# Softmax reciprocals for two tiles in one VectorE instruction, with all five engines' programs in a new order

## The chip, the cores and the metric

The kernel runs on all 8 cores of one Trainium2 chip. Each core has five engines that run programs of their own and meet at semaphores: TensorE (PE in the profile: matrix products and transposes), VectorE (DVE), ScalarE (ACT), GpSimd (POOL) and SyncE (SP, which here only issues transfers from HBM). The metric is the device time of the slowest core in microseconds (us). The cores work on different rows and never talk to each other, so that the slowest one alone sets the time. The profile is of one execution and, where nothing else is said, of its slowest core, core 2.

## The reference

One transformer layer on x of shape 2 x 512 x 512, in float32. With int4 codes held as int32, a weight is (code - 8) times a scale for each block of 128 inputs and each output column:

```python
q, k, v = layernorm(x) @ Wq, layernorm(x) @ Wk, layernorm(x) @ Wv   # 32 heads of q, 8 of k and v, 128 wide
q, k = rope(q), rope(k)                       # four q heads share a k and a v head
attn = softmax(q @ k.T / sqrt(128) + causal mask)
x = x + (attn @ v) @ Wo
x = x + (silu(rmsnorm(layernorm(x)) @ gate) * (rmsnorm(...) @ up)) @ down   # 1792 wide
```

## The kernel before, in words

Four cores share one batch. Each has all 512 tokens of it for keys and values and 128 of them, in four tiles of 32, as queries. Attention goes over 8 groups (g = 0 to 7), each with one k and v head and its four q heads. The four heads' 32 queries of a tile stand side by side, so that a score tile has 128 rows; tile n of a group sees (n + 1) x 128 keys. In the text a step is written name.part@group, as it stands in the kernel's tables: masked.3@0 is the step `masked` for tile 3 of group 0.

The steps of a group, with their engines and lines, are these.

- SP loads codes (`load`, L541), and for the output weights the scales too (L544). The FFN's weights come by L548, in four chunks of gate and up.
- POOL or ACT turn codes into float16 (`convert`, L427 and L425).
- PE multiplies (`project`, L970 for Q and L974 for K and V): four products K0 to K3, then Q0 to Q3, then V0 to V3, one for each block of 128 inputs. The products take turns in two PSUM banks, so that a product can only start when the one before the last has been read.
- ACT reads the first product of the four (`scaled`, L633, L630), DVE adds the other three (`summed`, L778, L774).
- Rope: ACT swaps halves (`swap`, L662), POOL and DVE multiply and add (`cosine` L484, `sine` L459, `rope_sum` L491).
- PE makes a tile of scores (`scores`, L983), DVE adds the mask and finds the row's extreme (`masked`, L788), ACT takes the exponential and sums the row (`exp`, L640), DVE takes the reciprocal of the sum (`recip`, L795), POOL multiplies the tile by it (`normed`, L470), PE transposes it (`turn`, L992) and ACT copies it out of PSUM (`copy_pt`, L648). The tiles of probabilities have three buffers, so that masked of tile i waits for the turn of tile i - 3.
- PE multiplies with v (`turn_v` L1000, `values` L1015) and with the output weights: two heads by weights that DVE dequantizes (`weigh` L803, `out` L1023), two heads by the exact codes in two halves (`exact` L682, `o_hi` L676, `o_lo` L813, `exact_out` L1035 and L1036, `scale_exact` L821, `to_own` L605).

After the last group come a second norm and the FFN (`z.turn`, `unit` L1108 and L1135, `turn_h` L1143), for which DVE and ACT split the weights in a high and a low part (`split_hi` L500, `split_lo` L508).

What sets the order is a table for each engine (SP_STEPS, POOL_STEPS, ACT_STEPS, DVE_STEPS, PE_STEPS). An engine runs its table from the first to the last step and waits at each step for the semaphores that the step names; nothing overtakes. A table may put steps of three groups side by side, so that PE projects group g + 2 while the softmax of group g runs.

Of the kernel before, what the change touches and what calls it, by code (L numbers as in the profile page):

```python
# [1226 lines left out]
```

## Time and profile before

| | before |
|---|---|
| median of 3 runs | 185.62 us (185.46 to 186.21) |
| the profiled execution | 186.22 us |
| its span, slowest core | 184.1 us |
| the cores' spans | 179.8 to 184.1 us |
| PE, DVE, ACT, POOL busy | 164.3, 154.7, 112.6, 106.4 us |

The span reaches from the first to the last instruction of a core. The 2.1 us between the span of the slowest core and the execution's time lie around the program. Busy time counts an engine's instructions alone; on PE neighbouring matmuls overlap, so that the sum of their durations says less than the distance between their starts. The granted clock is the share of full speed that TensorE had.

### The profile page before, as it was taken

What the parts mean: (1) busy time and instruction counts of PE and PEld (TensorE: products, weight loads), DVE (VectorE), ACT (ScalarE), POOL (GpSimd) and SP (SyncE); (2) the same over time, 40 slices, a digit from 0 to 9 for tenths busy, and PEclk for the clock granted to TensorE, in tenths of its full rate; (3) what the DMA queues carried; (4) which work ended last, traced back from release to release, by engine and by line L of the source; (5) the groups of instructions that cost most, each with busy time, mean ns of one, the idle gap of its engine ahead of it and who ended that gap; (6) DMA issues with size and microseconds to landing.
All of it is one profiled execution on the core that took longest, in us unless ns stands there. A gap on an engine that the chain in (4) does not pass through costs nothing.

```text
span 184.1 us, 3152 instructions; the slowest of 8 cores (179.8 to 184.1 us)
## 1 busy us (share of the span) xinstructions
PE 164.3 (89%) x928; PEld 106.5 (58%) x928; DVE 154.7 (84%) x356; ACT 112.6 (61%) x248; POOL 106.4 (58%) x103
## 2 busy tenths in 40 slices
PE   6865576789899899999989998999999999999993
PEld 6754134236546456666557655865666645888871
DVE  1887998579988999989999997998859997699961
ACT  3154356948868968889757965986766043271810
POOL 2037499838658899979959995879874000000000
PEclk9999999799999999999999999999999999999999
DMA  5899999925999989999649998997792596000001
GB/s 139 231 293 248 318 301 315 345 100 127 341 306 325 333 265 274 340 338 306 253 109 304 308 402 253 306 299 290 228 392 82 199 343 259 0 2 0 0 0 57
DMA packets 8512, 42.96 MB, mean 233 GB/s; under 512 B 944, under 2 KB 1328, under 8 KB 4528
## 3 DMA queue, kind: packets, MB, share of 16 engines
q1 hardware_dynamic: 8496, 42.77, 71.5%
q8 instruction: 7, 0.11, 0.2%
q14 instruction: 9, 0.07, 0.1%
HBM read 42.50 MB, written 0.26 MB: 232 GB/s over the span
## 4 chain that ended last, share of the span: by engine, by line
PE 47%; DMA 12%; DVE 8%; issue 4%; POOL 3%; ACT 0%; DVEq 0%; ACTq 0%
PE bank L1135 11%; DMA codes_in<-qkv_codes 7%; PE bank L1023 6%; PE bank L1015 6%; DMA codes_in<-o_codes 5%; PE bank L983 4%; PE bank L1108 4%; PE bank L974 4%; PE bank L992 3%; PE bank L970 3%; POOL codes L427 2%; PE bank L1035 1%; PE bank L1036 1%; DVE w_lo L508 1%; DVE part L778 1%
## 5 line engine op out<-in xcount | busy, mean ns | idle before, releaser
L974 PE MATMUL bank<-xt_hi,codes 128*128 128x512 f16 x60 | 23.3, 388 | 7.9 <-DVE acc L774 2.4
L470 POOL TENSOR_SCALAR probs<-probs,recips 128x128 f32<-128x128 f32 (+3 forms) x32 | 20.6, 649 | 12.5 <-DVE recips L795 12.2
L778 DVE SCALAR_TENSOR_TENSOR part<-bank,scales_sb,part 128x512 f32<-128x512 f32 x32 | 23.9, 746 | 3.9 <-ACT part L633 2.5
L427 POOL TENSOR_SCALAR codes<-codes_in 128x512 f16<-128x512 int32 (+1 forms) x17 | 20.7, 1220 | 9.0 <-DMA codes_in<-qkv_codes 6.6
L983 PE MATMUL bank<-roped 128*128 128x128 f32 (+3 forms) x64 | 23.4, 457 | 0.1
L974 PE MATMUL bank<-xt_lo,codes 128*128 128x512 f16 x60 | 23.2, 387 | 0.0
L662 ACT ACTIVATE swapped<-acc 64x512 f32<-64x512 f32 x32 | 20.1, 629 | 3.6 <-DVE acc L774 2.7
L640 ACT ACTIVATE probs<-probs,lowest 128x128 f32<-128x128 f32 (+3 forms) x32 | 17.9, 561 | 5.7 <-DVE lowest L788 5.4
L605 POOL TENSOR_TENSOR own<-own,scaled_o 128x512 f32<-128x512 f32 x14 | 20.0, 1426 | 1.9 <-DVE scaled_o L821 1.6
L970 PE MATMUL bank<-xt_hi,codes 128*128 128x128 f16 x128 | 17.3, 220 | 3.5 <-POOL codes L427 1.6
L774 DVE SCALAR_TENSOR_TENSOR part<-bank,scales_sb,part 128x128 f32<-128x128 f32 x64 | 18.0, 342 | 1.9 <-ACT part L630 1.0
L974 PEld LDWEIGHTS bank<-xt_hi,codes 128*128 128x128 f16 x60 | 5.9, 98 | 23.0 <-DVE acc L774 4.7
L1015 PE MATMUL bank<-pt,v_sb 128*128 128x128 f32 (+3 forms) x70 | 18.8, 413 | 0.0
L1023 PE MATMUL bank<-o_weights,o_sb 128*128 128x512 f32 x36 | 18.2, 602 | 0.0
L970 PE MATMUL bank<-xt_lo,codes 128*128 128x128 f16 x128 | 17.2, 219 | 0.0
L970 PEld LDWEIGHTS bank<-xt_hi,codes 128*128 128x128 f16 x128 | 12.3, 98 | 8.0 <-issue 3.1
L1015 PEld LDWEIGHTS bank<-pt,v_sb 128*128 128x128 f32 x70 | 12.3, 190 | 7.4 <-issue 4.4
L788 DVE CUSTOM_DVE_ANT_0 probs<-bank,mask_sb 128x128 f32<-128x128 f32 (+3 forms) x32 | 15.2, 480 | 1.4 <-PE bank L983 1.0
L633 ACT ACTIVATE part<-bank,scales_sb 128x512 f32<-128x512 f32 x16 | 11.0, 685 | 8.1 <-PE bank L974 6.8
L803 DVE SCALAR_TENSOR_TENSOR o_weights<-codes_in,o_scales_sb 128x512 f32<-128x512 int32 x18 | 15.8, 889 | 0.0
L648 ACT ACTIVATE pt<-bank 128x128 f32<-128x128 f32 (+3 forms) x32 | 13.3, 436 | 1.4 <-PE bank L992 1.3
L630 ACT ACTIVATE part<-bank,scales_sb 128x128 f32<-128x128 f32 x32 | 9.1, 371 | 8.0 <-PE bank L970 8.0
(108 smaller groups left out, 389.9 us busy)
## 6 DMA issues: line engine op xcount, KB each, us to landing
codes_in<-qkv_codes SPq DMA_DIRECT2D x8, 1024.0 KB, 9.5
codes_in<-o_codes SPq DMA_DIRECT2D x8, 1024.0 KB, 10.5
o_scales_sb<-o_scales SPq DMA_DIRECT2D x8, 1024.0 KB, 9.9
codes_in<-qkv_codes SPq DMA_DIRECT2D x16, 256.0 KB, 8.6
codes_in<-down_w SPq DMA_DIRECT2D x1, 3584.0 KB, 12.8
gate<-gate_w SPq DMA_DIRECT2D x3, 1024.0 KB, 10.5
up<-up_w SPq DMA_DIRECT2D x3, 1024.0 KB, 13.5
up<-x SPq DMA_DIRECT2D x4, 256.0 KB, 4.0
```

What stands on the lines that cost most here:

```text
L427: last = ops.tensor_scalar(dst, src, -8.0, 1.0, ALU.add, ALU.mult)
L470: last = ops.tensor_scalar(p, p, by, 1.0, ALU.mult, ALU.mult)
L605: nc.gpsimd.tensor_tensor(own[:], own[:], scaled_o[:, i % 2], ALU.add).then_inc(own_added, 1)
L662: nc.scalar.activation(swapped[to, w], acc[of, w], ACT.Copy).then_inc(swap_done[w], 1)
L774: last = nc.vector.scalar_tensor_tensor(out=head_of(dst, h), in0=head_of(src[:], h), scalar=by, in1=head_of(so_far, h), op0=ALU.mult, op1= ...
L778: last = nc.vector.scalar_tensor_tensor(out=dst, in0=src[:], scalar=by, in1=so_far, op0=ALU.mult, op1=ALU.add)
L970: last = nc.tensor.matmul(to, wq[:, h, kb], own, start=xx is xt_hi, stop=xx is xt_lo)
L974: last = nc.tensor.matmul(dst[:], wk[:, kb], xx[:, kb], start=xx is xt_hi, stop=xx is xt_lo)
L983: nc.tensor.matmul(s_bank[nn % 2][:, 0:seen(n)], roped[:, g % 2, Q, n * P:(n + 1) * P], roped[:, g % 2, K, 0:seen(n)], start=True, stop=Tr ...
L1015: last = nc.tensor.matmul(to[:, u:end], v_sb[:, t], pt[:, t, u:end], start=t == 0, stop=t == end - 1)
L1023: nc.tensor.matmul(y_bank[:], o_sb[:, g % 2, n * OWN:(n + 1) * OWN], o_weights[:, nn % WEIGHTS], start=nn == 0, stop=g == NKV - 1 and n == ...
L1135: last = nc.tensor.matmul(dst, xx[:, first + k], ww[:, slot, at], start=at_first, stop=at_last)
```

## The change

`recip` now takes two columns of the sums at once. It is called for the odd tiles alone (1 and 3), covers the tile before as well, waits until the exponentials of both are there, and raises its semaphore by two. Each group thus has two reciprocals in place of four. `normed` waits as before for the count of its own tile.

```diff
             def recip(g, n):
                 nn = TT * g + n
                 dve.wait_ge(p_exp, nn + 1)
-                nc.vector.reciprocal(recips[:, nn:nn + 1], sums[:, nn:nn + 1]).then_inc(p_recip, 1)
+                nc.vector.reciprocal(recips[:, nn - 1:nn + 1], sums[:, nn - 1:nn + 1]).then_inc(p_recip, 2)
```

All five tables are written anew; what each step does is the same. A line of DVE_STEPS, before and now:

```diff
-    rope_sum.Q@0 summed.Q1@1 masked.0@0 summed.Q2@1 recip.0@0 summed.Q3@1 masked.1@0 masked.2@0 summed.V1@1 recip.1@0
+    rope_sum.Q@0 masked.0@0 summed.Q1@1 masked.1@0 summed.Q2@1 recip.1@0 summed.Q3@1 masked.2@0 masked.3@0 summed.V1@1
```

DVE in group 0, from rope_sum.Q@0 on, before (part and acc are summed, probs is masked, recips is recip):

```order
L491 TENSOR_TENSOR roped<-roped,swapped 128x512
L774 SCALAR_TENSOR_TENSOR part<-bank,scales_sb,part 128x4x32 x4
L788 ISA probs,lowest<-bank,mask_sb 128x128
L788 ISA lowest 128x1
L774 SCALAR_TENSOR_TENSOR part<-bank,scales_sb,part 128x4x32 x4
L795 RECIPROCAL recips<-sums 128x1
L774 SCALAR_TENSOR_TENSOR acc<-bank,scales_sb,part 128x4x32 x4
```

The same place now (the lines are two lower):

```order
L489 TENSOR_TENSOR roped<-roped,swapped 128x512
L786 ISA probs,lowest<-bank,mask_sb 128x128
L786 ISA lowest 128x1
L772 SCALAR_TENSOR_TENSOR part<-bank,scales_sb,part 128x4x32 x4
L786 ISA probs,lowest<-bank,mask_sb 128x256
L786 ISA lowest 128x1
L772 SCALAR_TENSOR_TENSOR part<-bank,scales_sb,part 128x4x32 x4
L793 RECIPROCAL recips<-sums 128x2
L772 SCALAR_TENSOR_TENSOR acc<-bank,scales_sb,part 128x4x32 x4
```

The two masked steps moved ahead of one summed step each, and the reciprocal in front of summed.Q3@1 is now the one that needs two exponentials.

ACT at the same place, before (the row with four parts is scaled.Q0@1, codes is convert.V@1, swapped is swap.K@1, the row that ends in 128x128 is exp.0@0 and the one in 128x256 exp.1@0):

```order
L630 ACTIVATE part<-bank,scales_sb 128x4x32 x4
L640 ACT_TABLE_LOAD
L640 ACTIVATE probs,sums<-probs,lowest 128x128
L425 ACTIVATE codes<-codes_in 128x512
L662 ACTIVATE swapped<-acc 64x512 x2
L633 ACTIVATE part<-bank,scales_sb 128x512
L654 ACTIVATE v_sb<-bank 128x512
L640 ACTIVATE probs,sums<-probs,lowest 128x256
```

And now:

```order
L628 ACTIVATE part<-bank,scales_sb 128x4x32 x4
L660 ACTIVATE swapped<-acc 64x512 x2
L638 ACT_TABLE_LOAD
L638 ACTIVATE probs,sums<-probs,lowest 128x128
L423 ACTIVATE codes<-codes_in 128x512
L638 ACTIVATE probs,sums<-probs,lowest 128x256
```

swap.K@1 went ahead of the table load and of exp.0@0, and exp.1@0 went ahead of copy_v@0 and scaled.V0@1.

PE around values.1@0, before (bank<-pt,v_sb is values.1@0, the rows of codes in front of it are project.V1@2 and V2@2):

```order
L974 MATMUL bank<-xt_hi,codes 128x512
L974 MATMUL bank<-xt_lo,codes 128x512
L1015 MATMUL bank<-pt,v_sb 128x512
L1015 MATMUL bank<-pt,v_sb 128x384
L1015 MATMUL bank<-pt,v_sb 128x256
L1015 MATMUL bank<-pt,v_sb 128x128
L974 MATMUL bank<-xt_hi,codes 128x512
L974 MATMUL bank<-xt_lo,codes 128x512
```

And now:

```order
L968 MATMUL bank<-xt_hi,codes 128x4x32
L968 MATMUL bank<-xt_lo,codes 128x4x32
L1013 MATMUL bank<-pt,v_sb 128x512
L1013 MATMUL bank<-pt,v_sb 128x384
L1013 MATMUL bank<-pt,v_sb 128x256
L1013 MATMUL bank<-pt,v_sb 128x128
L972 MATMUL bank<-xt_hi,codes 128x512
L972 MATMUL bank<-xt_lo,codes 128x512
```

values.1@0 now follows project.Q3@2 and stands ahead of the first V product of group 2, where it followed the third. On SP the rope tables come ahead of V@0, O@0 ahead of V@2, the small chunk of the FFN's weights (load_ffn@4) right after O@1, no FFN chunk stands between O@3 and O@5 any more, and the first chunk (load_ffn@1) is the last. In the second norm DVE takes y.rstd@0 before split_lo.2@0 and split_lo.3@0, where it took it behind three splits.

## Rows read from the trace of the kernel before

**Rows 1.** The page: its head and section 1.

```profile
span 184.1 us, 3152 instructions; the slowest of 8 cores (179.8 to 184.1 us)
PE 164.3 (89%) x928; PEld 106.5 (58%) x928; DVE 154.7 (84%) x356; ACT 112.6 (61%) x248; POOL 106.4 (58%) x103
```

**Rows 2.** The cores: span and mean granted clock.

```profile
core 2: 184.1 us, clock 0.991
core 3: 180.2 us, clock 0.991
```

**Rows 3.** Core 3 by stage: length, busy PE, PEld, DVE, ACT, POOL; PEclk, DMA, GB/s.

```profile
23.00:36.00 13.00, 10.55 (x65) 5.06 (x65) 11.21 (x30) 10.77 (x21) 12.58 (x11) 1.00 0.99 324
36.00:48.00 12.00, 10.29 (x70) 6.18 (x71) 11.23 (x32) 9.95 (x25) 8.56 (x9) 1.00 0.83 294
...
60.00:74.00 14.00, 13.76 (x86) 8.18 (x85) 13.64 (x38) 11.07 (x27) 13.66 (x14) 1.00 0.96 323
...
104.80:141.50 36.70, 36.70 (x181) 23.18 (x181) 32.12 (x74) 25.24 (x58) 27.09 (x25) 1.00 0.77 259
```

**Rows 4.** Groups of DVE, core 2: xcount, busy us, mean ns, idle before.

```profile
L795 DVE RECIPROCAL recips<-sums 128x1 f32<-128x1 f32 x32 | 4.6, 152 | 0.2 <-ACT probs L640 0.2
```

**Rows 5.** DVE of core 3 in order of time: start, length.

```profile
28.31 1.12 DVE L774 SCALAR_TENSOR_TENSOR part<-bank,scales_sb,part 128x128 f32<-128x128 f32 x4 [0.50 <-ACT part L630]
29.67 0.29 DVE L788 CUSTOM_DVE_ANT_0 probs<-bank,mask_sb 128x128 f32<-128x128 f32 x1 [0.24 <-PE bank L983]
...
30.93 0.16 DVE L795 RECIPROCAL recips<-sums 128x1 f32<-128x1 f32 x1
31.20 1.12 DVE L774 SCALAR_TENSOR_TENSOR acc<-bank,scales_sb,part 128x128 f32<-128x128 f32 x4
...
36.90 0.75 DVE L778 SCALAR_TENSOR_TENSOR part<-bank,scales_sb,part 128x512 f32<-128x512 f32 x1 [0.27 <-ACT part L633]
...
45.41 0.74 DVE L778 SCALAR_TENSOR_TENSOR part<-bank,scales_sb,part 128x512 f32<-128x512 f32 x1
...
47.67 0.15 DVE L795 RECIPROCAL recips<-sums 128x1 f32<-128x1 f32 x1
47.74 0.67 DVE L803 SCALAR_TENSOR_TENSOR o_weights<-codes_in,o_scales_sb 128x512 f32<-128x512 int32 x1
```

**Rows 6.** ACT of core 3 in order of time: start, length.

```profile
27.07 1.14 ACT L630 ACTIVATE part<-bank,scales_sb 128x128 f32<-128x128 f32 x4 [1.34 <-PE bank L970]
28.22 1.28 ACT L640 ACT_TABLE_LOAD   x1
30.01 0.40 ACT L640 ACTIVATE probs<-probs,lowest 128x128 f32<-128x128 f32 x1 [0.50 <-DVE lowest L788]
...
30.56 0.63 ACT L425 ACTIVATE codes<-codes_in 128x512 f16<-128x512 int32 x1
31.22 1.28 ACT L662 ACTIVATE swapped<-acc 64x512 f32<-64x512 f32 x2
```

**Rows 7.** PE of core 3: values.1@0.

```profile
45.20 2.32 PE L1015 MATMUL bank<-pt,v_sb 128*128 128x512 f32 x8
```

**Rows 8.** ACT of core 2: the table load before the second norm, and its neighbour.

```profile
141.48 1.28 ACT L727 ACT_TABLE_LOAD   x1
142.78 0.20 ACT L727 ACTIVATE unused<-ident 128x1 f32<-128x1 f32 x1
```

**Rows 9.** Core 2, ACT and PE: group 5's codes arrive late.

```profile
112.76 1.06 ACT L682 ACTIVATE o_exact<-codes_in 128x1024 fp32r<-128x1024 int32 x1 [3.21 <-DMA codes_in<-o_codes]
...
114.96 0.47 PE L1035 MATMUL bank<-o_exact,o_hi 128*128 128x512 f32 x1 [0.59 <-DVE o_lo L813]
```

**Rows 10.** DVE of core 2 in the second norm: split_lo, variance, y.rstd.

```profile
147.47 2.28 DVE L508 TENSOR_TENSOR w_lo<-gate,w_hi 128x2048 fp32r<-128x2048 f32 x1
...
150.99 0.16 DVE L940 TENSOR_TENSOR rstd<-rstd,moments 128x1 f32<-128x1 f32 x1
...
154.33 0.15 DVE L943 RECIPROCAL rstd<-root 128x1 f32<-128x1 f32 x1
```

More of the change, by code:

```diff
@@ new lines @@
+    summed.V2@1 recip.3@0 summed.V3@1 weigh.0@0 summed.K1@2 summed.K2@2 sine.Q@1 summed.K3@2 rope_sum.Q@1 summed.Q1@2
+    masked.0@1 summed.Q2@2 summed.Q3@2 weigh.1@0 masked.1@1 summed.V1@2 summed.V2@2 recip.1@1 summed.V3@2 sine.Q@2
+    masked.2@1 summed.K1@3 summed.K2@3 masked.3@1 summed.K3@3 rope_sum.Q@2 o_lo@0 summed.Q1@3 recip.3@1 summed.Q2@3
+    summed.Q3@3 masked.0@2 scale_exact.0@0 summed.V1@3 summed.V2@3 masked.1@2 summed.V3@3 weigh.0@1 masked.2@2
+    summed.K1@4 recip.1@2 summed.K2@4 scale_exact.1@0 masked.3@2 sine.Q@3 summed.K3@4 rope_sum.Q@3 summed.Q1@4
@@ new lines @@
+    recip.3@2 summed.Q2@4 o_lo@1 summed.Q3@4 scale_exact.0@1 masked.0@3 masked.1@3 summed.V1@4 summed.V2@4 weigh.1@1
+    summed.V3@4 masked.2@3 summed.K1@5 weigh.0@2 recip.1@3 summed.K2@5 summed.K3@5 scale_exact.1@1 masked.3@3 sine.Q@4
+    summed.Q1@5 rope_sum.Q@4 recip.3@3 summed.Q2@5 o_lo@2 summed.Q3@5 weigh.1@2 scale_exact.0@2 masked.0@4 summed.V1@5
+    summed.V2@5 masked.1@4 scale_exact.1@2 sine.Q@5 masked.2@4 summed.V3@5 recip.1@4 rope_sum.Q@5 summed.K1@6
+    summed.K2@6 masked.3@4 o_lo@3 summed.K3@6 weigh.0@3 weigh.1@3 recip.3@4 summed.Q1@6 summed.Q2@6 masked.0@5
@@ new lines @@
+    scale_exact.0@3 summed.Q3@6 masked.1@5 masked.2@5 summed.V1@6 recip.1@5 summed.V2@6 scale_exact.1@3 summed.V3@6
+    weigh.0@4 summed.K1@7 summed.K2@7 masked.3@5 weigh.1@4 sine.Q@6 summed.K3@7 rope_sum.Q@6 recip.3@5 summed.Q1@7
+    o_lo@4 summed.Q2@7 masked.0@6 masked.1@6 summed.Q3@7 scale_exact.0@4 recip.1@6 masked.2@6 scale_exact.1@4
+    summed.V1@7 masked.3@6 sine.Q@7 rope_sum.Q@7 recip.3@6 summed.V2@7 o_lo@5 masked.0@7 summed.V3@7 masked.1@7
+    scale_exact.0@5 weigh.0@5 weigh.1@5 recip.1@7 scale_exact.1@5 masked.2@7 masked.3@7 recip.3@7 o_lo@6 weigh.0@6
@@ new lines @@
+    scores.0@1 scores.1@1 project.Q2@2 project.Q3@2 values.1@0 project.V0@2 project.V1@2 scores.2@1 project.V2@2
+    turn_v@1 project.V3@2 project.K0@3 turn.0@1 project.K1@3 turn.1@1 project.K2@3 scores.3@1 project.K3@3
+    project.Q0@3 project.Q1@3 scores.0@2 project.Q2@3 scores.1@2 exact_out.0@0 project.Q3@3 turn.2@1 project.V0@3
+    turn.3@1 project.V1@3 project.V2@3 turn_v@2 exact_out.1@0 project.V3@3 project.K0@4 scores.2@2 project.K1@4
+    project.K2@4 scores.3@2 project.K3@4 turn.0@2 project.Q0@4 values.1@1 project.Q1@4 project.Q2@4 out.0@0 scores.0@3
@@ new lines @@
+    turn.1@6 turn.2@6 exact_out.0@5 turn.3@6 scores.2@7 out.1@4 exact_out.1@5 turn_v@7 scores.3@7 turn.0@7 values.1@6
+    out.0@5 out.1@5 exact_out.0@6 turn.1@7 turn.2@7 out.0@6 exact_out.1@6 turn.3@7 out.1@6 values.0@7 values.1@7 own@0
+    out.0@7 out.1@7 out.2@7 out.3@7 warm.z@6 warm.z@5 warm.z@4 warm.z@0 warm.z@1 warm.z@7 warm.z@2 warm.z@3 z.turn@0
+    unit.0@0 unit.1@0 unit.2@0 unit.3@0 turn_h.0@0 unit.4@0 unit.5@0 turn_h.1@0 unit.6@0 turn_h.2@0 unit.7@0 unit.8@0
+    unit.9@0 turn_h.3@0 unit.10@0 unit.11@0""")
```

133 lines of the change are left out of this document (53 added, 80 removed).

## The prediction

> **What bounds the kernel now.** I read the page's head first: PE is busy for 164.3 of 184.1 us and DVE for 154.7, more than the other engines [rows 1]. The list of cores came next. Core 2 is the slowest with 184.1 us, while core 3, at the same mean clock, needs 180.2 [rows 2]. The two run the same program, so I argue from core 3, and take the change of its time over to the slowest core. Then the stages of core 3. From 104.8 to 141.5 us PE is busy for all of 36.70 us, with DVE at 32.12. From 60 to 74 both are nearly full, 13.76 and 13.64 of 14. Before that neither is: from 23 to 36 PE works 10.55 of 13 us and DVE 11.21, from 36 to 48 they work 10.29 and 11.23 of 12 [rows 3]. So the program has two halves. Up to about 60 us the engines wait for each other and PE falls behind for good; from then on the rest of the work goes through PE without a hole, and whatever PE is late at 60 us it is late at the end. Both ways of winning or losing follow: the waits before 60 us, and new holes after.
>
> **The removed instructions.** 32 reciprocals of 152 ns become 16 [rows 4]. What one costs its neighbours is less than that, since DVE's instructions overlap: the reciprocal at 47.67 us is followed by the next instruction at 47.74, 0.07 us later [rows 5]. So 16 x 0.07 = 1.1 us of DVE, by the mean duration at most 16 x 0.152 = 2.4. Half of it falls in groups 0 to 3 and is contained in the walk below. The other 8, 0.6 us, count only where DVE sets the pace after 60 us. DVE has slack from 104.8 us on, so I take 0.2 us off, between nothing and 1.2. The cost of a reciprocal over two columns isn't in the trace. The row for one column bounds it from below at 0.15, and the masked tile of 128 columns from above at 0.29 us [rows 5]; I take that of one column.
>
> **The added wait, group 0.** recip.1@0 stands where recip.0@0 stood, ahead of summed.Q3@1, and needs exp.1@0. ACT's steps before it, from the end of scaled.Q0@1 at 27.07 + 1.14 = 28.21: swap.K@1 1.28, the table load 1.28, exp.0@0 0.55 (from 30.01 to the start of the next step at 30.56), convert.V@1 0.63, and exp.1@0, wider, some 0.7 by the same rows; with small distances ACT is done at about 32.65 [rows 6]. Before, the table load was hidden: it ran from 28.22 to 29.50, and exp.0@0 waited for the mask until 30.01 anyway [rows 6]. DVE comes to the reciprocal earlier: masked.0@0 fits into the 0.50 us in which DVE waited for scaled.Q0@1, then summed.Q1@1, masked.1@0 at about 0.35 and summed.Q2@1, each sum 1.04 to its neighbour, so from 28.7 to about 31.2 [rows 5]. It then waits for 1.45 us, where recip.0@0 at 30.93 was followed by summed.Q3@1 at 31.20 [rows 5]. Queued behind the reciprocal are summed.Q3@1 and with it the PSUM bank that project.V1@1 needs. Waits that go in return, because scores.0@0 no longer comes behind project.Q2@1 and the V sums are later than ACT: 0.24 ahead of masked.0@0 and 0.27 ahead of summed.K1@2, and masked.0@0 in the hole saves about 0.2 [rows 5]. Together 1.45 - 0.7 = 0.75 us lost. From both sides: if ACT is ahead of DVE nothing is lost and the 0.7 won; if the wait comes back at each group's first pair with 0.25 us it is 0.75 + 7 x 0.25 = 2.5.
>
> **values.1@0 ahead of the V products, group 2.** It takes PE for 2.32 us [rows 7]. It stood behind project.V2@2, and DVE could start summed.V1@2 at 45.41, while PE was on it [rows 5, 7]. Now project.V0@2 comes behind it, and ACT's scaled.V0@2 behind that. Carried on from above, PE ends values.1@0 2.3 us after it starts at about 44.0, DVE has nothing left from about 46.5 on, and scaled.V0@2 is done at about 47.2: 0.65 us. recip.1@1 then waits for exp.1@1, which follows swap.Q@2 on ACT, for some 0.25 more. Together 0.9; nothing if PE gets to values.1@0 a microsecond earlier, 1.9 if later by as much.
>
> **From 60 us on.** With DVE at 13.64 of 14 us [rows 3] a DVE that is behind holds PE up over the two banks. In the new order I find PE ready for project.Q1@4 and project.K1@5 about 0.2 us before the bank each; I take 0.4 us, between 0 and 5 x 0.8, a group's pair coming a little late each time. Against it stand holes that go: 14.00 - 13.76 = 0.24 us of core 3 between 60 and 74 [rows 3], and the 0.59 us on the slowest core at 114.96, where PE waited for o_lo, DVE for o_hi, and ACT had stood 3.21 us for the codes O@5 [rows 9]. Those codes shared the queue with an FFN chunk that has moved away. I take 0.85 for the two, at most that, at least none.
>
> **The end.** y.rstd@0 is now in front of split_lo.2@0, and waits for ACT's root, which follows z.hi@0. That costs DVE about a microsecond, but split_lo.4@0, which took 2.28 us at 147.47, is behind and no longer ahead [rows 10]. unit.2@0 should start within 0.1 us of before. The first FFN chunk is issued last, at about 131 us by the same chain of waits on the weights, with 2 MB to move at the 259 GB/s of that stage [rows 3]: 8 us, before unit.0@0 needs it. That is 0.1 us, between 0 and 1.
>
> **The sum.** Waits of group 0 0.75, group 2 0.9, banks 0.4, end 0.1, less 0.2 and 0.85: +1.1 us. I round to 1.0, since the pieces overlap. Against the profiled execution, 186.22 us with its span of 184.1, that is 187.2. The median of the runs is 0.6 below the profiled execution, so 186.6 us.
>
> **A rule on the table load.** The row says that the load takes 1.28 us and that the next instruction starts 0.02 us after its end, at 142.78 [rows 8]. The Trainium skill (ScalarE: Activation LUTs, What ACT_TABLE_LOAD costs) puts a drain of 1380 ns on top of the 1283 ns of the load at each switch. By the row an exposed load costs 1.28 us, which is in the sum; by the rule the wait at recip.1@0 would be 1.38 us longer and the kernel at 188.0. The trace agrees on the load and shows no drain.
>
> **The rivals.** (1) Faster: the new order closes more early holes than it opens. PE of core 3 stands for 13.00 - 10.55 = 2.45 us in one stage and 1.71 in the next [rows 3], and turn.0@0, turn.1@0 and masked.3@0 now come sooner, so that the chain through the three buffers is shorter and weigh.0@0 is out of the way early. If half of these 4.2 us goes and none of my two waits comes, with 0.85 of the later holes but new ones of 1.4, it is -1.5: 184.1 us. For it: both engines have room there. Against it: the reciprocal's position behind a swap and a table load. (2) No change: the two waits cost what the holes give, 185.6. (3) Slower by much: the chain of a group closes on itself. normed.2 now waits for exp.3, exp.3 for masked.3, that for turn.0, and turn.0 for exp.1. If in each of five full groups PE reaches turn.2 before normed.2 is done, by 0.6 us, that is 3.0: 188.6. It decides once less than about 5 us of PE's work stands between turn.0 and turn.2; at group 4 I count about 5.3, which is close. (4) The drain of the table load shows as time when the load isn't covered, +2.4 in all: 188.0.
>
> **How the numbers follow.** My forecast, 186.6, has 0.32. Rival 1 has 0.30, rival 2 0.25, rival 3 0.10, and rival 4 0.03, as no row speaks for it. A measurement here tells changes of over 0.5% apart, 0.9 us; the forecast lies just over it. Slower 0.32 + 0.10 + 0.03 = 0.45, same 0.25, faster 0.30. The forecast's own range is 185.6 to 188.0. The range for 8 in 10 takes in most of rival 1 and the lower half of rival 3: 183.7 to 188.9.
>
> **What would show it.** In the profile of the changed kernel the reciprocals are 16, near 150 ns. On DVE a wait of over 1 us stands ahead of the first of them, released by ACT's exp; without it the first step is wrong. Ahead of the first V sum of group 2 stands a wait of about 0.6 for ACT. PE has no hole over 0.5 us between 66 us and the end of attention, and none on o_lo near 114; if it has several on normed, rival 3 is right. The distance from project.K0@1 to project.K0@4, at which I cut the stages of core 3 (23 and 60 us), grows from 37 us to about 38 on a core at full clock; if it shrinks, rival 1 is right, and the whole sign with it.

## The result, and the profile after

The changed kernel takes 188.26 us (median of 13 runs, 186.82 to 190.7), the kernel before 185.58 us beside it (184.18 to 186.29). The ratio is 1.0123, with a 95% interval of 1.009 to 1.0156: slower by about 2.3 us, where 1.0 was forecast. These medians are over all 13 runs; every ratio and mean below is over the fast runs alone, those in which neither half of the chip was slowed, and over these the changed kernel's median is 187.70 us.

All cores moved. Each run lists the span of every core; the first three columns are means of these, in us. The last column is the mean time divided by that of the kernel before beside it. Before has a row for each group of runs that shared it; the last four experiments ran on another chip than the first eight.

| kernel | fastest core | median core | slowest core | ratio, 95% interval | quotient of mean times |
|---|---|---|---|---|---|
| before, beside e1 to e4 (18 runs) | 179.6 | 181.4 | 183.6 | | |
| before, beside e5 to e8 (21 runs) | 179.8 | 181.2 | 183.4 | | |
| before, beside e9 to e12, second chip (24 runs) | 179.8 | 181.2 | 183.4 | | |
| after | 181.6 | 183.7 | 185.7 | 1.0123 (1.009 to 1.0156) | 1.012 |
| e1_unpair | 181.1 | 183.3 | 186.0 | 1.0108 (1.0063 to 1.0152) | 1.013 |
| e2_preload | 180.1 | 182.7 | 185.6 | 1.0106 (1.0073 to 1.0139) | 1.011 |
| e3_own_early | 181.3 | 182.5 | 184.6 | 1.0052 (1.0023 to 1.0081) | 1.005 |
| e4_weigh5 | 183.1 | 184.6 | 187.1 | 1.017 (1.0121 to 1.022) | 1.019 |
| e5_ffn1 | 181.4 | 183.4 | 186.1 | 1.0093 (1.0054 to 1.0133) | 1.014 |
| e6_three | 180.2 | 181.0 | 182.5 | 0.9898 (0.986 to 0.9936) | 0.995 |
| e7_before_own_late | 180.7 | 182.1 | 184.5 | 1.0045 (1.0009 to 1.0082) | 1.005 |
| e8_before_preload | 180.6 | 181.8 | 183.6 | 1.0 (0.9966 to 1.0034) | 1.001 |
| e9_four (second chip) | 179.9 | 181.0 | 182.9 | 0.9977 (0.9948 to 1.0006) | 0.998 |
| e10_before_v1 (second chip) | 180.1 | 181.3 | 183.4 | 1.0002 (0.9973 to 1.0031) | 1.000 |
| e11_four (second chip) | 188.9 | 192.0 | 193.7 | 1.0556 (1.0519 to 1.0592) | 1.055 |
| e12_own_preload (second chip) | 180.1 | 181.2 | 183.0 | 0.9983 (0.9949 to 1.0017) | 0.998 |

For most kernels the last two columns agree to about 0.002. For e5_ffn1 and e6_three they don't: e6_three's 184.53 us against 185.52 is 0.995, above the whole interval of its recorded ratio, and its slowest core is 0.9 us faster than before, not 1.9. What makes the recorded ratios of these two lower isn't known, so for them I go by the times and the cores.

The page's head and section 1, the slowest core, which answer to [rows 1]:

```profile
span 186.2 us, 3152 instructions; the slowest of 8 cores (181.3 to 186.2 us)
PE 164.1 (88%) x928; PEld 105.2 (56%) x928; DVE 152.9 (82%) x340; ACT 112.2 (60%) x248; POOL 103.3 (55%) x103
```

DVE has 16 instructions fewer and is busy 1.8 us less, and no engine does more work. The 2.1 us that this span is longer are all waiting. To find them I cut each core at the same steps of PE's table. Given is the distance in us from one step to the next, in the profiled execution.

| stretch | before | after | after, cores 6 and 2 | after, core 0 |
|---|---|---|---|---|
| K0@1 to K0@4 | 36.9 to 40.4 | 38.5 to 39.2 | 38.7, 39.0 | 39.2 |
| K0@4 to K0@5 | 14.0 to 14.2 | 14.3 to 16.2 | 14.3, 14.3 | 15.7 |
| K0@5 to K0@7 | 30.7 | 30.1 to 30.2 | 30.1, 30.2 | 30.2 |
| K0@7 to V3@7 | 19.2 to 20.5 | 17.4 | 17.4, 17.4 | 17.4 |
| V3@7 to the end of out.3@7 | 17.5 | 19.9 to 22.3 | 20.0, 20.0 | 22.3 |

Three different things show. The first stretch is longer than on the best cores of before (36.9 to 37.6 on four of them) on every core alike. The second and the last are longer on some cores alone, up to 1.9 and 2.3 us over the others. And the last two together are 37.4 on an undisturbed core, where they were 36.7 at best and 38.0 at worst.

The new order also took something away. On the other four cores of before the first stretch took 38.5 to 40.4 us, so that its mean over the eight cores grew by 0.6 us only, from 38.3 to 39.0. The slowest core of each kernel shows it best: from core 2 of before to core 0 of after the first stretch shrank by 1.2 us, while K0@4 to K0@5 grew by 1.5 and K0@5 to the end of out.3@7 by 1.4.

The first stretch on core 6, which ran at the full clock, in three pieces (K0@1, K0@2, K0@3, K0@4); the columns are as in [rows 3]:

```profile
22.15:35.67 13.52, 10.29 (x64) 4.82 (x64) 10.88 (x30) 9.14 (x21) 10.39 (x9) 1.00 0.94 319
35.67:48.66 12.99, 11.46 (x73) 6.61 (x74) 12.10 (x26) 9.61 (x22) 8.84 (x9) 1.00 0.48 148
48.66:60.81 12.15, 10.71 (x72) 6.24 (x73) 11.45 (x31) 9.88 (x24) 9.52 (x11) 1.00 0.94 307
```

On core 3 of before the same pieces are 12.25, 12.44 and 12.26 us long. The loss is 1.27 us in the first piece and 0.55 in the second, and 0.11 is won in the third: 1.7 together. Core 3 is the best core of before, though: its three others at full clock took 12.9 to 13.8 us for the first piece. Core 2 of after looks longer in its first piece, 13.92, but had a granted clock of 0.89 there, so it isn't the one to read; four more cores at 0.91 to 0.93 took 14.1, the three at full clock 13.4 to 13.5.

DVE of core 2 at the first reciprocal, in order of time (start, length; in brackets the idle time before it and its releaser):

```profile
27.78 0.29 DVE L786 CUSTOM_DVE_ANT_0 probs<-bank,mask_sb 128x128 f32<-128x128 f32 x1 [0.79 <-PE bank L981]
...
29.37 1.12 DVE L772 SCALAR_TENSOR_TENSOR part<-bank,scales_sb,part 128x128 f32<-128x128 f32 x4
31.58 0.17 DVE L793 RECIPROCAL recips<-sums 128x2 f32<-128x2 f32 x1 [1.09 <-ACT probs L638]
```

ACT of the same core, where the exponentials come from:

```profile
27.38 1.28 ACT L660 ACTIVATE swapped<-acc 64x512 f32<-64x512 f32 x2
28.68 1.28 ACT L638 ACT_TABLE_LOAD   x1
29.97 0.40 ACT L638 ACTIVATE probs<-probs,lowest 128x128 f32<-128x128 f32 x1
...
30.89 0.49 ACT L638 ACTIVATE probs<-probs,lowest 128x256 f32<-128x256 f32 x1
```

masked.0@0 ends at 28.07, so exp.0@0 could start there; swap.K@1 and the table load hold it until 29.97, and DVE stands 1.09 us. In [rows 6] the same load ended before the mask was there. This is the wait that the prediction named. New beside it is the 0.79 ahead of masked.0@0.

Now core 0. The chain that ended last, its shares by line:

```profile
PE bank L1133 11%; DMA own<-x_own 7%; DMA o_scales_sb<-o_scales 6%; PE bank L1021 5%; PE bank L1013 5%; PE bank L1106 4%; PE bank L968 4%; PE bank L972 3%; PE bank L981 3%; POOL probs L468 2%; PE bank L990 2%; POOL own L603 1%; POOL swapped L457 1%; POOL roped L482 1%; DVE w_lo L506 1%
```

```profile
52.09 12.97 DMA own<-x_own
...
130.75 11.33 DMA o_scales_sb<-o_scales
```

The second fence is the chain in order of time: start and length of a piece. Two transfers stand in the chain of the slowest core for 13.0 and 11.3 us. The first on GpSimd of core 0, in order of time:

```profile
60.87 1.90 POOL L425 TENSOR_SCALAR codes<-codes_in 128x2048 f16<-128x2048 int32 x1
65.20 1.27 POOL L603 TENSOR_TENSOR own<-own,scaled_o 128x512 f32<-128x512 f32 x1 [2.43 <-DMA own<-x_own]
66.44 0.38 POOL L468 TENSOR_SCALAR probs<-probs,recips 128x128 f32<-128x128 f32 x1
```

and what it does to PE, and the other transfer's effect there:

```profile
66.88 0.33 PE L990 MATMUL bank<-ident,probs 128*128 128x128 f32 x1 [1.62 <-POOL probs L468]
...
142.99 1.10 PE L1021 MATMUL bank<-o_weights,o_sb 128*128 128x512 f32 x2 [1.25 <-DVE o_weights L801]
144.64 2.84 PE L1021 MATMUL bank<-o_weights,o_sb 128*128 128x512 f32 x6 [0.55 <-DVE o_weights L801]
```

and on DVE, which the second transfer holds:

```profile
142.16 0.69 DVE L801 SCALAR_TENSOR_TENSOR o_weights<-codes_in,o_scales_sb 128x512 f32<-128x512 int32 x1 [4.04 <-DMA o_scales_sb<-o_scales]
```

to_own.0@0 needs x_own, which the change loads behind O@1 and the small FFN chunk, 52 us into the program instead of 18. GpSimd waits 2.43 us for it, and queued behind is normed.0@2 (the 0.38 at 66.44), without which PE can't turn the tile. The same step on core 2 waited 1.02 us and cost PE nothing. The second transfer, O@7's scales, holds DVE at weigh.0@7 for 4.04 us and PE at out.0@7 and out.1@7 for 1.80.

### The profile page after: what moved, and what is told of

It reads as the page before. It is cut to its first block, busy times and chain, and to the rows that moved or that the text cites. A ratio compares the mean times of both kernels' runs of the same rounds, so it can differ in the third digit from the quotient of the medians.

```text
span 186.2 us, 3152 instructions; the slowest of 8 cores (181.3 to 186.2 us)
## 1 busy us (share of the span) xinstructions
PE 164.1 (88%) x928; PEld 105.2 (56%) x928; DVE 152.9 (82%) x340; ACT 112.2 (60%) x248; POOL 103.3 (55%) x103
## 4 chain that ended last, share of the span: by engine, by line
PE 40%; DMA 13%; POOL 7%; DVE 7%; issue 6%; SPq 1%; DVEq 1%; POOLq 0%
PE bank L1133 11%; DMA own<-x_own 7%; DMA o_scales_sb<-o_scales 6%; PE bank L1021 5%; PE bank L1013 5%; PE bank L1106 4%; PE bank L968 4%; PE bank L972 3%; PE bank L981 3%; POOL probs L468 2%; PE bank L990 2%; POOL own L603 1%; POOL swapped L457 1%; POOL roped L482 1%; DVE w_lo L506 1%
## 5 line engine op out<-in xcount | busy, mean ns | idle before, releaser
L972 PE MATMUL bank<-xt_hi,codes 128*128 128x512 f16 x60 | 23.8, 397 | 4.9 <-DVE acc L772 1.7
L468 POOL TENSOR_SCALAR probs<-probs,recips 128x128 f32<-128x128 f32 (+3 forms) x32 | 19.5, 617 | 12.3 <-DVE recips L793 12.0
L425 POOL TENSOR_SCALAR codes<-codes_in 128x512 f16<-128x512 int32 (+1 forms) x17 | 21.8, 1284 | 4.8 <-DMA codes_in<-qkv_codes 3.6
L981 PE MATMUL bank<-roped 128*128 128x128 f32 (+3 forms) x64 | 22.5, 443 | 0.1
L603 POOL TENSOR_TENSOR own<-own,scaled_o 128x512 f32<-128x512 f32 x14 | 18.3, 1304 | 3.8 <-DMA own<-x_own 2.4
L1021 PE MATMUL bank<-o_weights,o_sb 128*128 128x512 f32 x36 | 18.2, 602 | 1.8 <-DVE o_weights L801 1.8
L801 DVE SCALAR_TENSOR_TENSOR o_weights<-codes_in,o_scales_sb 128x512 f32<-128x512 int32 x18 | 14.4, 816 | 4.0 <-DMA o_scales_sb<-o_scales 4.0
L990 PE MATMUL bank<-ident,probs 128*128 128x128 f32 x80 | 13.4, 277 | 3.4 <-POOL probs L468 3.4
L646 ACT ACTIVATE pt<-bank 128x128 f32<-128x128 f32 (+3 forms) x32 | 13.5, 438 | 3.5 <-PE bank L990 3.2
```

Of the source, the lines that this page charges most:

```text
L425: last = ops.tensor_scalar(dst, src, -8.0, 1.0, ALU.add, ALU.mult)
L468: last = ops.tensor_scalar(p, p, by, 1.0, ALU.mult, ALU.mult)
L603: nc.gpsimd.tensor_tensor(own[:], own[:], scaled_o[:, i % 2], ALU.add).then_inc(own_added, 1)
L972: last = nc.tensor.matmul(dst[:], wk[:, kb], xx[:, kb], start=xx is xt_hi, stop=xx is xt_lo)
L981: nc.tensor.matmul(s_bank[nn % 2][:, 0:seen(n)], roped[:, g % 2, Q, n * P:(n + 1) * P], roped[:, g % 2, K, 0:seen(n)], start=True, stop=Tr ...
L1021: nc.tensor.matmul(y_bank[:], o_sb[:, g % 2, n * OWN:(n + 1) * OWN], o_weights[:, nn % WEIGHTS], start=nn == 0, stop=g == NKV - 1 and n == ...
```

## The experiments

Theory A: the table load that stands bare, and the pair that waits behind it, cost every core 1 to 2 us before K0@4. Theory B: the two late transfers cost the slow cores 1 to 3 us and so set the maximum. Rival C: the pair itself costs it, as an instruction or as a wait for the second tile.

### e1_unpair: the instruction alone

```diff
-    ... recip.1@0 ...
+    ... recip.0@0 recip.1@0 ...          (so at all 16 places)
-nc.vector.reciprocal(recips[:, nn - 1:nn + 1], sums[:, nn - 1:nn + 1]).then_inc(p_recip, 2)
+nc.vector.reciprocal(recips[:, nn:nn + 1], sums[:, nn:nn + 1]).then_inc(p_recip, 1)
```

> The changed kernel with each two-column reciprocal replaced by two one-column ones that stand side by side in its place: every wait of the pair is kept, only the instruction differs. 16 more DVE instructions of 0.1 to 0.15 us each, 2.0 us of DVE work over 120 us. Theory A (the gain of a paired instruction is hidden, since DVE waits somewhere in nearly every stage): within 0.5 us of the changed kernel, so a ratio of 1.010 to 1.017 to the kernel before. Rival (DVE's queue is the bound beside TensorE): 1 to 2 us more, a ratio of 1.018 to 1.024. Rival C (the two-column form itself costs the 2.3 us): near 1.000.

The ratio is 1.0108, against 1.0123 for the changed kernel: no difference. The group on DVE, core 3 of this kernel:

```profile
L795 DVE RECIPROCAL recips<-sums 128x1 f32<-128x1 f32 x32 | 3.8, 151 | 1.8 <-ACT probs L640 1.6
```

and of the changed kernel, core 2:

```profile
L793 DVE RECIPROCAL recips<-sums 128x2 f32<-128x2 f32 x16 | 2.5, 156 | 2.3 <-ACT probs L638 2.3
```

A reciprocal over two columns takes 156 ns, one over one column 151. The 16 that the pair saves come to nothing. The instruction isn't the cost either, so the first half of rival C falls. The second half has something. Its expectation says that the edit keeps every wait; it doesn't: recip.0@0 waits for its own tile alone again. K0@1 to K0@4 is 38.1 to 38.3 us in place of 38.5 to 39.2, and 0.33 of that lies in the second piece (12.67 for 13.00) on every core. It is 0.8 us in the mean of the cores, part of it granted clock in the first piece, and the time doesn't follow: two cores of this kernel needed 17.8 and 18.0 us from K0@4 to K0@5 (see e2_preload).

### e2_preload: the table load in ACT's idle time

```diff
-    scaled.V0@0 swap.Q@0 scaled.K0@1 scaled.Q0@1 swap.K@1 exp.0@0 ...
+    scaled.V0@0 swap.Q@0 scaled.K0@1 table.Exp@0 scaled.Q0@1 swap.K@1 exp.0@0 ...
+                if name == "table" and at == "Exp":
+                    nc.scalar.activation(unused[:, 3:4], ident[:, 0:1], ACT.Exp)
```

> The changed kernel with one tiny Exp activation on ScalarE behind scaled.K0@1, where ScalarE is idle, so that the table load of 1.28 us no longer stands between masked.0@0 and exp.0@0. Theory A (the exposed load and the pair's wait at recip.1@0 make the stretch up to 60 us longer on every core): DVE's wait of 1.1 us ahead of the first reciprocal falls under 0.3 us, the stretch from K0@1 to K0@4 falls by 0.5 to 1.1 us, and the time by as much: a ratio of 1.006 to 1.010. Theory B (two late transfers on the slow cores set the maximum): the wait goes, but the time stays within 0.5 us, a ratio of 1.010 to 1.015, since the transfer lands when it lands. Rival (the gain moves to the next wait, for the running sums in the PSUM banks): wait gone, stretch unchanged.

ACT of core 3, in order of time:

```profile
24.26 1.28 ACT L724 ACT_TABLE_LOAD   x1
25.56 0.20 ACT L724 ACTIVATE unused<-ident 128x1 f32<-128x1 f32 x1
26.93 1.14 ACT L628 ACTIVATE part<-bank,scales_sb 128x128 f32<-128x128 f32 x4 [1.17 <-PE bank L970]
28.10 1.28 ACT L660 ACTIVATE swapped<-acc 64x512 f32<-64x512 f32 x2
29.40 0.40 ACT L638 ACTIVATE probs<-probs,lowest 128x128 f32<-128x128 f32 x1
```

The load has gone to where ACT still waits 1.17 us afterwards, and costs nothing. The first reciprocal on DVE follows its sum at once, and K0@1 to K0@4 takes 37.3 to 38.0 us on every core in place of 38.5 to 39.2. A is right on its stretch: 1.2 us. But the time is within the interval of the changed kernel. The table says where it went: the fastest core gained 1.5 us (181.6 to 180.1), the median core 1.0 and the slowest nothing (185.7 to 185.6). GpSimd on core 3, its group of to_own:

```profile
L603 POOL TENSOR_TENSOR own<-own,scaled_o 128x512 f32<-128x512 f32 x14 | 18.3, 1304 | 4.2 <-DMA own<-x_own 2.8 <-DVE scaled_o L821 1.1
```

The late transfer is still there, and K0@4 to K0@5 is now 14.3 to 18.0 us, where it was 14.3 to 16.2. But little of the gain is lost in the wait itself. The cores reach K0@4 1.3 us earlier in the mean, they also issue the load earlier, and it lands 1.1 us earlier, so that GpSimd waits 0.2 us longer. What the two worst cores lose besides is granted clock. PE of core 3:

```profile
65.74 0.33 PE L992 MATMUL bank<-ident,probs 128*128 128x128 f32 x1 [1.98 <-POOL probs L468]
...
66.36 4.07 PE L1015 MATMUL bank<-pt,v_sb 128*128 128x512 f32 x8
```

Behind the hole of 1.98 us the granted clock is 0.50 from 66.39 us on, for 3.4 us, and values.1@1 takes 4.07 us, where it took 2.38 on core 4, which kept its clock. Core 5 has the same behind a hole of 2.50. In the profiled executions of e1_unpair, e2_preload and e5_ffn1 two cores each show it, behind holes of 1.96 to 2.54 us at turn.0@2, and they are the six that need 17.6 to 18.2 us. No other core has a fallen clock there. Not every such hole is followed by it: core 7 of the changed kernel had 2.12 us and kept its clock, so the cause isn't shown. Over the eight runs the slowest core's mean clock was 0.980, in those of the changed kernel 0.991. So B is right that the late transfer keeps the slowest core where it is, by its wait and by the clock behind it.

### e3_own_early: x_own where it was

```diff
-    ... load.V@1 load.Q@1 load_small.mask@0 ... load_ffn@4 load_small.own@0 load.V@6
+    ... load.V@1 load.Q@1 load_small.own@0 load_small.mask@0 ... load_ffn@4 load.V@6
```

> The changed kernel with the load of x_own issued again ahead of the mask's, as in the kernel before, in place of 52 us. Theory B: GpSimd's wait for x_own (2.4 us on core 0, 1.0 us on core 2) is gone, the hole of 1.6 us ahead of turn.0@2 with it, and the slowest core gains 0.8 to 1.6 us: a ratio of 1.004 to 1.008. Theory A: the slow cores catch up only to the others, whose stretch to K0@4 is 1.7 to 2.1 us too long as before; time down by under 0.4 us, a ratio over 1.010. Rival: the transfer now holds back the loads behind it (mask, Q@2, O@0) and masked.0@0 waits longer, no gain.

GpSimd of core 2, in order of time:

```profile
61.21 1.90 POOL L425 TENSOR_SCALAR codes<-codes_in 128x2048 f16<-128x2048 int32 x1
63.19 1.60 POOL L603 TENSOR_TENSOR own<-own,scaled_o 128x512 f32<-128x512 f32 x1
```

The load stands ahead of the mask again and is issued at 13 us, earlier than the 18 of before. No wait, and K0@4 to K0@5 is 14.3 us on all eight cores. The ratio falls from 1.0123 to 1.0052, 1.3 us, and the median core gains 1.2. This load alone is more than half of the slowdown. What is left, 1.0 us, is the size that the forecast had for the rest. K0@1 to K0@4 is still 38.5 to 39.2, as before the edit.

### e4_weigh5: O@7 asked for earlier

```diff
-    o_lo@4 summed.Q2@7 masked.0@6 masked.1@6 summed.Q3@7 scale_exact.0@4 recip.1@6 ... scale_exact.0@5 weigh.0@5 weigh.1@5
+    o_lo@4 weigh.0@5 summed.Q2@7 masked.0@6 masked.1@6 summed.Q3@7 scale_exact.0@4 weigh.1@5 recip.1@6 ... scale_exact.0@5
```

> The changed kernel with weigh.0@5 and weigh.1@5 on DVE ahead of scale_exact.1@4 and its neighbours, so that the buffers of the O weights come free earlier and the last O transfer (codes and scales of group 7) is issued some 3 to 5 us earlier. Theory B: DVE's wait of 4.0 us for the scales on core 0 (1.8 us of holes on TensorE at out.0@7 and out.1@7) is gone and the slowest core gains 1.0 to 1.8 us: a ratio of 1.003 to 1.007. Theory A: this core loses its last hole but another core with the same late start takes its place; under 0.6 us, a ratio over 1.009. Rival: the two weigh instructions, 1.3 us, now delay the sums of group 7 and TensorE waits for a bank: slower by up to 1 us.

A miss, and the last rival in it is what happened. The stretches K0@7 to V3@7 and V3@7 to the end of out.3@7 on core 2, columns as in [rows 3]:

```profile
109.33:128.38 19.05, 18.00 (x99) 10.65 (x99) 18.16 (x43) 14.24 (x33) 13.55 (x15) 1.00 0.71 229
128.38:148.22 19.84, 19.84 (x85) 12.31 (x83) 14.02 (x26) 12.27 (x28) 11.44 (x12) 1.00 0.74 263
```

and of e3_own_early, core 2, for comparison:

```profile
106.60:124.01 17.41, 17.20 (x98) 10.86 (x98) 15.78 (x41) 14.09 (x34) 13.04 (x15) 1.00 0.84 253
124.01:145.29 21.28, 20.51 (x85) 12.14 (x83) 14.23 (x28) 12.14 (x28) 11.60 (x12) 1.00 0.73 239
```

The hole at out.0@7 is gone: PE is busy for 19.84 of 19.84 us, and the stretch is 19.8 to 19.9 us on all eight cores, in place of 19.9 to 22.3. But DVE is now busy for 18.16 of 19.05 us ahead of it, and PE waits over the banks for its sums: 1.6 us more on every core. The two weigh steps, brought ahead of the sums of group 7, made DVE the bound of that stretch.

### e5_ffn1: FFN chunk 1 no longer last

```diff
-    ... load.O@4 load.O@5 load_ffn@3 load.O@6 load.O@7 load_ffn@1
+    ... load.O@4 load_ffn@1 load.O@5 load_ffn@3 load.O@6 load.O@7
```

> The changed kernel with the load of FFN chunk 1 issued behind O@4's instead of last, so that nothing runs beside the scales of O@7. Theory B1 (on slow cores these scales land 11 us after issue because this core and its neighbours draw FFN chunk 1 at the same time): the scales land within 6 us, DVE's wait of 4.0 us ahead of weigh.0@7 is gone, V3@7 to the end of out.3@7 is 19.85 to 20.0 us on every core in place of 19.9 to 22.3, and the slowest core gains 0.8 to 1.8 us: a ratio of 1.004 to 1.008. Rival B2 (the scales are late because O@7 is issued late, 130 us instead of 127): the wait stays, ratio 1.010 to 1.014. Rival: chunk 1 now delays O@5 and the last V and K weights, slower.

V3@7 to the end of out.3@7 is 19.9 to 20.0 us on all eight cores, as B1 expected, with a wait for the scales of at most 1.2 us; they landed 6.5 to 8.4 us after issue, not within the 6 expected. The time didn't follow (1.0093, and 1.014 by the mean times): K0@4 to K0@5 was up to 18.2 us in this execution, because of x_own and a granted clock of 0.90 to 0.91 in that stretch on the two slowest cores, and those cores set the maximum.

### e12_own_preload and e6_three: the terms together

```diff
# e12_own_preload
-    ... scaled.K0@1 scaled.Q0@1 ...                       (ACT)
+    ... scaled.K0@1 table.Exp@0 scaled.Q0@1 ...
-    ... load_small.mask@0 ... load_ffn@4 load_small.own@0 ... (SP)
+    ... load_small.own@0 load_small.mask@0 ... load_ffn@4 ...
# e6_three: these two, and
-    ... load.O@4 load.O@5 load_ffn@3 load.O@6 load.O@7 load_ffn@1
+    ... load.O@4 load_ffn@1 load.O@5 load_ffn@3 load.O@6 load.O@7
```

> The changed kernel with x_own early and the Exp table loaded in idle time, FFN chunk 1 left last. With x_own early alone 1.0052, with all three 0.990. If the table's 1.0 us now counts on every core, the GpSimd wait being gone: 0.998 to 1.001, and chunk 1 beside the scales is worth the other 0.8 to 1 per cent. If the table's edit counts for all of it and chunk 1 for nothing, as its run alone suggests (1.009): 0.988 to 0.993.

> The changed kernel with three edits together: x_own's load early, FFN chunk 1 behind O@4, and the Exp table loaded in ScalarE's idle time. Early x_own alone gave 1.0052. If the three terms are separate (A: 1.0 us up to 60 us on every core, which the table's edit alone gave and GpSimd's wait for x_own took back on the slow cores; B: x_own; B1: the scales), their sum is 1.3 + 1.0 + 0.8 us and the time is 185.0 to 185.6: a ratio of 0.996 to 1.001. If only the late transfers count (no A), 1.001 to 1.005.

With x_own early the table's edit counts at last: 0.9983, against 1.0052 without it. That is 1.3 us, from an edit that by itself gave the slowest core nothing (the two ran on different chips, each against its own runs of before). On the median core the two edits simply add up: 1.0 and 1.2 us alone, 2.5 together. Only the slowest core hid one behind the other. All three edits together give a median of 184.22 us; by the mean times that is 0.995 of before, faster by 1.0 us, and 3.2 us faster than the changed kernel. The cores of e6_three:

```profile
core 0: 180.7 us, clock 0.989
...
core 4: 182.3 us, clock 0.998
...
core 7: 179.8 us, clock 0.999
```

The spread of 2.5 us is smaller than the 4.3 of before. K0@1 to K0@4 is 37.3 to 37.4 us on seven cores, as on the best of before, and the late V and K stretches that some cores of before had (K0@7 to V3@7 up to 20.5) aren't there: 17.4 on all. The median core is 0.2 us faster than before, the slowest 0.9. How much of the last step is chunk 1's is open. e12_own_preload and e6_three ran on different chips, and the wait for the scales is still there in e6_three, DVE of core 4:

```profile
L803 DVE SCALAR_TENSOR_TENSOR o_weights<-codes_in,o_scales_sb 128x512 f32<-128x512 int32 x18 | 14.2, 808 | 3.1 <-DMA o_scales_sb<-o_scales 3.1
```

With chunk 1 out of the way V3@7 to out.3@7 is still 19.9 to 21.4 us (e12: 19.9 to 22.2). So B1 isn't all of it. The eight cores are closer together in time in e6_three than in e5_ffn1; they issue O@7's scales within 2.2 us of each other there and within 6.3 us in e5_ffn1, and the scales take 6.8 to 10.4 us against 6.5 to 8.4. That asking at the same moment makes them late would fit, but wasn't tested.

### e9_four: the pair without its waits

```diff
# e6_three, with the edit of e1_unpair
```

> The three edits that gave 0.990 (Exp table loaded in idle time, x_own early, FFN chunk 1 behind O@4) with each paired reciprocal as two one-column instructions in its place. The question is what the pair itself is worth once the waits around it are gone. Theory A (nothing: DVE's extra 2.0 us lie in its waits): 0.988 to 0.992. Rival (DVE now bounds, the pair is worth its 2 us): 0.995 to 1.001. Other rival (the pair costs by making the first normalisation of a group wait for the second Exp, as the unpaired kernel's stretch from K0@1 to K0@4 of 38.2 in place of 38.8 us hints): 0.984 to 0.988.

The ratio is 0.9977, higher than e6_three's 0.9898 on another chip, and by the recorded ratios one would credit the pair with 1.5 us, by the mean times (0.998 and 0.995) with 0.5. The cores bear neither out. The median core is 181.0 us in both, the fastest 179.9 and 180.2. The stretches on a core without a late transfer are 37.3, 14.3, 17.4 and 19.9 us in both, with 30.2 and 30.1 between K0@5 and K0@7. Only the slowest core differs, 182.9 against 182.5, and its excess lies in V3@7 to out.3@7 (21.1 on core 6), the wait for the scales. So on an undisturbed core the 16 instructions saved are worth about 0.1 us (81.89 against 81.79 from K0@4 to the end of out.3@7), and the rest of the difference isn't settled. The pair's wait for its second tile, which cost something in the changed kernel, costs nothing here: 37.3 us from K0@1 to K0@4 with and without it.

### e7_before_own_late: the same load late in the kernel before

```diff
-    load.Q@1 load_small.rope_k@0 load_small.rope_q@0 load.K@4 load_small.own@0 load_small.mask@0 ...   (SP)
+    load.Q@1 load_small.rope_k@0 load_small.rope_q@0 load.K@4 load_small.mask@0 ... load.K@6 load_small.own@0
-    ... sine.K@3 normed.0@2 rope_sum.K@3 to_own.0@0 ...   (POOL)
+    ... sine.K@3 to_own.0@0 normed.0@2 rope_sum.K@3 ...
```

> The kernel before, its tables unchanged but for two moves of the change: x_own's load behind K@6's (issued at some 48 us instead of 18), and to_own.0@0 ahead of normed.0@2 on GpSimd. Theory B: the transfer lands at 60 to 65 us, GpSimd waits for it by 0 to 2.5 us, TensorE waits ahead of turn.0@2, and the time grows by 0.5 to 1.8 us: a ratio of 1.003 to 1.010. Theory A: the late load takes nothing by itself, within 0.3 us of the kernel before.

The ratio 1.0045 is in the range expected from B, but for another reason. GpSimd of core 6, in order of time:

```profile
61.65 1.28 POOL L459 TENSOR_TENSOR swapped<-swapped,rope_k_sb 128x512 f32<-128x512 f32 x1
62.89 1.27 POOL L605 TENSOR_TENSOR own<-own,scaled_o 128x512 f32<-128x512 f32 x1
64.14 0.37 POOL L470 TENSOR_SCALAR probs<-probs,recips 128x128 f32<-128x128 f32 x1
```

and PE behind it:

```profile
64.56 0.33 PE L992 MATMUL bank<-ident,probs 128*128 128x128 f32 x1 [1.30 <-POOL probs L470]
```

x_own had landed in time, 0.6 to 1.9 us before it was needed, on all eight cores; it was issued at 47.0 to 48.9 us here, and at 50.8 to 53.0 in the changed kernel. What costs is the position: to_own.0@0 takes 1.27 us ahead of normed.0@2, PE waits 1.30 us for it, and K0@4 to K0@5 is 15.2 us on all eight cores in place of 14.0. In the changed kernel the same position costs an undisturbed core 0.3 us at most (14.3). So this run tells what stands behind GpSimd there, not what the late load does in the kernel before.

### e8_before_preload and e10_before_v1: the controls

```diff
# e8_before_preload: the kernel before, with
-    ... scaled.K0@1 swap.K@0 scaled.Q0@1 ...
+    ... scaled.K0@1 table.Exp@0 swap.K@0 scaled.Q0@1 ...
# e10_before_v1: the kernel before, with
-    load.Q@1 load_small.rope_k@0 load_small.rope_q@0 load.K@4 ... load.K@3 load.V@1 ...
+    load.Q@1 load_small.rope_k@0 load_small.rope_q@0 load.V@1 load.K@4 ... load.K@3 ...
```

> The kernel before with the tiny Exp activation behind scaled.K0@1 and nothing else. Theory A says that here the load is hidden in part only: DVE's first reciprocal waits for exp.0@0 no more than 0.1 us, so the stretch from K0@1 to K0@4 changes by 0 to -0.4 us and the time stays within 0.5 us of the kernel before. Rival (the table load costs the kernel before as much as the changed one): 0.8 to 1.1 us faster, a ratio of 0.994 to 0.996, and then it is no part of the difference between the two.

> The kernel before with one move: V@1's load ahead of K@4's, as the change has it in effect. In the kernel before ScalarE's conversion of V@1 waits 0.9 us for this transfer on its slowest core and TensorE loses about 1.0 us ahead of V0@1 there. If the earlier load is a gain of the change that hides part of its losses: 0.5 to 1.0 us faster on the slowest core, a ratio of 0.994 to 0.998. Rival (the next late transfer takes its place, or the slowest core is slow for another reason): 0.998 to 1.002.

1.0 and 1.0002. In the kernel before the table load was hidden, so that its 1.2 us belong to the change. The earlier V@1 by itself isn't a gain that the change hides.

### e11_four: FFN chunk 3 last

```diff
# e6_three, with
-    ... load.O@5 load_ffn@3 load.O@6 load.O@7
+    ... load.O@5 load.O@6 load.O@7 load_ffn@3
```

> The three edits that gave 0.990, and FFN chunk 3 issued last, behind O@7, in place of ahead of O@6. DVE still waits 3.1 us for O@7's scales on its slowest core there (TensorE 0.9 us at out.0@7 and out.1@7). If the queue ahead of O@6 and O@7 is what makes them late: hole gone, 0.3 to 0.9 us faster, a ratio of 0.985 to 0.988. Rival (chunk 3 then lands beside O@7's scales and makes them later, as chunk 1 did): 0.990 to 0.995.

10 us slower, 1.0556. ACT of core 2 in order of time, and PE behind it:

```profile
142.23 1.91 ACT L498 ACTIVATE w_hi<-gate 128x2048 fp32r<-128x2048 f32 x1 [9.46 <-DMA gate<-gate_w]
```

```profile
144.56 1.09 PE L992 MATMUL bank<-ident,probs 128*128 128x128 f32 x4 [8.99 <-ACT pt L646]
```

I had taken chunk 3 for one that the FFN's last units need. It feeds split_hi.4@0, which stands ahead of copy_pt.1@7 in ACT's table: 9.46 us of ACT, 8.99 of PE. It says nothing on the scales.

## Why the prediction was right in direction and too small

1. The removed instructions. 16 of them at 156 ns, as forecast. Of the 0.2 us that I took off about 0.1 is there (e9_four; nothing in e1_unpair).
2. Group 0. The place, the releaser and the cause were right: 1.09 us of waiting, where 1.45 was worked out. The loss was sized too low, 0.75; the first piece is 1.27 us longer and taking the load away gives 1.2 back. The waits that I let go in return were partly replaced, by 0.79 ahead of masked.0@0.
3. Group 2. The wait of 0.65 ahead of summed.V1@2 did not come, that step of the working is wrong. Its V sum had 0.08. DVE and GpSimd of core 2:

```profile
45.02 1.49 DVE L801 SCALAR_TENSOR_TENSOR o_weights<-codes_in,o_scales_sb 128x512 f32<-128x512 int32 x1
...
46.92 1.63 DVE L776 SCALAR_TENSOR_TENSOR part<-bank,scales_sb,part 128x512 f32<-128x512 f32 x2
48.85 0.17 DVE L793 RECIPROCAL recips<-sums 128x2 f32<-128x2 f32 x1 [0.30 <-ACT probs L638]
```

```profile
44.07 1.90 POOL L425 TENSOR_SCALAR codes<-codes_in 128x2048 f16<-128x2048 int32 x1
```

   weigh.1@0 took 1.49 us, not the 0.67 of [rows 5], and DVE was busy until the V product was there. The 0.25 for the second pair came, with 0.30. The piece is 0.55 us longer, not 0.9, and PE's longest hole in it is elsewhere, 0.60 at turn.2@0.
4. From 60 us on. The hole on o_lo is gone. But an undisturbed core needs 81.9 us from K0@4 to the end of out.3@7 where core 3 of before needed 81.5: +0.4, where the banks' 0.4 less 0.24 gave +0.16. Core 3 never had a hole at o_lo; cores 2, 5 and 6 of before did, of 0.59 to 0.81.
5. The end. y.rstd waits 0.94 us and z.turn to unit.2 grows from 7.47 to 7.57 us, as forecast. For the last FFN chunk I asked only when the FFN needs it, not what else was landing then; the wait for O@7's scales, 4.04 us of DVE and 1.80 of PE on core 0, had no term.
6. The step that failed by leaving out: the new tables load x_own 34 us later and put to_own.0@0 ahead of normed.0@2. Neither the list of SP's moves ahead of the prediction nor its sum has this. That is 1.3 us of the 2.3 (e3_own_early). The trace of before had what was needed: to_own.0@0 came at 63.5 us on core 3 and four loads issued there between 44.97 and 47.15 landed 11.7 to 13.3 us later. A load issued at 52 us is then due at 64 to 65.
7. The step from core 3 to the slowest core. The change of one of the best cores was carried over to the slowest, but from core 2 of before to core 0 of after other things were lost and won: the stretch up to K0@4 shrank by 1.2 us, where 1.65 was to be lost, and 1.5 us were lost from K0@4 to K0@5 and 1.4 behind it, both where a transfer came late. That x_own aside the change costs 1.0 us, as the sum says, is in part luck.

For an undisturbed core the forecast of 38 us for K0@1 to K0@4 was near (38.66), and terms 2 and 3 together, 1.65, meet the 1.7 measured against core 3 of before, though by other shares; the mean of the eight cores grew by 0.6. On the slow cores holes of over 0.5 us came after 66 us that it had excluded, at two places: 1.62 to 2.12 us at turn.0@2, and on cores 0 and 4 0.55 to 1.25 at the outs of group 7. Rival 3 gave 188.6, close to the time, but for a chain that isn't there; turn.2 waits 0.60 us in group 0 and hardly later. Rival 2, no change, falls by the interval. Rival 1, faster, did not come, yet what it rested on is real: the cores that were slow in the first stretch of before are so no longer, and K0@5 to K0@7 fell by 0.5 us on every core. Rival 4 is excluded: the load ends at 29.96 and exp.0@0 starts at 29.97, in e2_preload 25.54 and 25.56. The Trainium skill (ScalarE: Activation LUTs, What ACT_TABLE_LOAD costs) adds a drain of 1380 ns; the trace shows none, and its 1.28 us for the load agree.

## What to carry to other kernels

Saving 16 instructions on an engine that waits anyway was worth about 0.1 us here; what the rewritten order did to the first wait of a dependence, and to the transfers it moved, was nearly the whole result. When one program runs on several cores and the slowest counts, look at fastest, median and slowest core apart: an edit that gains 1.5 us on the fastest and none on the slowest may have met a second limit there, and is worth trying again once that is gone. In this kernel the table load cost nothing where ScalarE had idle time of its own, and 1.2 us where the first exponential waited behind it.
